# Settling the last chunk ahead of the first expert transposes, and filling TensorE's waits there with matmuls of ones

**Profile.** One profiled execution on the slowest core, in us unless ns is written; L12 is line 12 of the kernel. 1 busy time (PEld: TensorE's weight loads), 2 busy tenths in 40 slices (PEclk: granted clock), 3 DMA queues, 4 the chain that ended last, 5 costly groups with the idle time before them and its releaser, 6 DMA issues.

```text
span 492.2 us, 8012 instructions
## 1 busy us (share of the span) xinstructions
PE 465.8 (95%) x2196; PEld 293.0 (60%) x2197; DVE 238.9 (49%) x667; ACT 169.9 (35%) x309; POOL 154.4 (31%) x299
## 2 busy tenths in 40 slices
PE   5998999989999999979999999999999999999990
PEld 5875444444444545444766666767676767676670
DVE  5883344454445776834688444343434343333330
ACT  1577544443444454412222222222223222222220
POOL 5487322222222110141224342333324242423230
PEclk9999999999999999988999999999999999999996
DMA  8990367767898776489601010101000010101000
GB/s 252 439 428 27 133 267 271 274 258 301 339 443 350 299 266 232 172 296 431 248 22 44 23 44 23 33 16 30 18 29 28 25 32 21 36 21 33 17 13 6
DMA packets 7892, 76.82 MB, mean 156 GB/s; under 512 B 2072, under 2 KB 2110, under 8 KB 4784
## 3 DMA queue, kind: packets, MB, share of 16 engines
q1 hardware_dynamic: 3600, 65.80, 33.1%
q0 software_dynamic: 4256, 10.52, 7.4%
HBM read 70.37 MB, written 7.52 MB: 158 GB/s over the span
## 4 chain that ended last, share of the span: by engine, by line
PE 78%; DVE 9%; DMA 5%; issue 3%; POOL 1%; DVEq 1%; ACT 0%; SPq 0%; POOLq 0%
PE p_agg L661 26%; PE p_agg L778 21%; PE p_y L800 20%; PE p_agg L790 5%; DMA x_sb<-x 3%; DMA x_sb<-x_rows,row_in 2%; PE p_y L694 2%; PE p_T L628 2%; PE p_T L761 1%; DVE xn L888 1%; DVE stats L863 1%; PE p_agg L637 1%; DVE xn L991 1%; DVE mv L870 0%; DVE stats L975 0%
## 5 line engine op out<-in xcount | busy, mean ns | idle before, releaser
L661 PE MATMUL p_agg<-arena 128*128 128x512 f16 x676 | 154.6, 379 | 0.7 <-ACT reuse L519 0.7
L778 PE MATMUL p_agg<-arena,x_sb 128*128 x256 | 118.2, 605 | 1.6 <-ACT x_sb L579 1.1
L800 PE MATMUL p_y<-arena,reuse 128*128 x496 | 117.5, 380 | 0.8 <-DVE reuse L1169 0.6
L800 PEld LDWEIGHTS p_y<-arena,reuse 128*128 128x128 f32 x496 | 91.5, 190 | 24.9 <-issue 15.3
L661 PEld LDWEIGHTS p_agg<-arena 128*128 128x128 bf16 x676 | 64.1, 99 | 69.6 <-ACT reuse L519 1.1
L427 POOL DMA_INDIRECT x_sb<-x_rows,row_in x33 | 34.4, 1043 | 152.8 <-DVE reuse L1195 151.5
L778 PEld LDWEIGHTS p_agg<-arena,x_sb 128*128 128x128 f32 x256 | 47.2, 195 | 49.5 <-issue 49.5
L537 ACT ACTIVATE arena<-arena 128x2688 bf16<-128x2688 uint16 x26 | 63.4, 2439 | 0.5
L1177 DVE COPY reuse<-p_agg 128x512 f32<-128x512 f32 x32 | 22.1, 690 | 62.3 <-PE p_agg L778 62.2
L1190 DVE TENSOR_TENSOR reuse<-p_y,x_sb 128x256 f32<-128x256 f32 x31 | 13.2, 425 | 77.5 <-PE p_y L800 75.2
L566 ACT ACTIVATE reuse<-p_agg,b_now 128x128 f32<-128x128 f32 x124 | 35.4, 368 | 43.0 <-PE p_agg L790 43.0
(11 more groups left out here) (172 smaller groups left out, 400.5 us busy)
## 6 DMA issues: line engine op xcount, KB each, us to landing
arena<-adj SPq DMA_DIRECT2D x13, 3328.0 KB, 11.6
arena<-w_exp SPq DMA_DIRECT2D x8, 2048.0 KB, 10.8
x_rows<-rows POOLq DMA_DIRECT2D x13, 260.0 KB, 5.0
x_sb<-x SPq DMA_DIRECT2D x1, 2304.0 KB, 13.6
x_sb<-x SPq DMA_DIRECT2D x1, 1024.0 KB, 5.2
x_sb<-b SPq DMA_DIRECT2D x1, 1024.0 KB, 13.8
x_sb<-x_rows,row_in POOLq DMA_INDIRECT x33, 2.8
out<-reuse,row_out POOLq DMA_INDIRECT x31, 2.5
```

What stands on the lines that cost most here:

```text
L661: nc.tensor.matmul(p_agg[c % 2][:, j, :], adj_half[c % ADJ_BUFS][:, k, j * P:(j + 1) * P, 1], h_parts[:, k, :, :], start=k == 0, stop=k == ...
L778: last = nc.tensor.matmul(p_h[:, n * 512:(n + 1) * 512], fxT[:, k, :], arena[:, bass.ds(at + (k * HID + n * 512), 512)], start=k == 0, sto ...
L800: last = nc.tensor.matmul(p_y[:, 0:D], hT_sb[:, j, :], arena[:, bass.ds(at + (DK * HID + j * D), D)], start=j == 0, stop=j == HB - 1)
```

**Timings so far.**

| what | us |
|---|---|
| median of 3 runs | 494.48 |
| the profiled execution, its time | 494.0 |
| its span | 492.2 |
| TensorE matmuls busy in it | 465.8 (95%) |
| VectorE busy | 238.9 (49%) |
| ScalarE busy | 169.9 (35%) |
| GpSimd busy | 154.4 (31%) |
| mean granted clock of TensorE | 0.985 |

**Reference program.**

```python
H_ = jnp.einsum('nd,hde->hne', layernorm(x), W)          # projection
x = x + jnp.einsum('nm,hme->hne', adj, H_) + b           # aggregation, heads side by side
xf = layernorm(x)
scores = softmax(xf @ Wg + bg)                           # router
e, sc = argmax(scores), max(scores)                      # per row
x = x + (relu(xf @ W1[e] + b1[e]) @ W2[e] + b2[e]) * sc
```

**Modification.**

`settle` of the last chunk moves ahead of `transpose_fx(0)`. Three groups of matmuls of a 128 x 128 f32 tile of ones, written to columns 384 to 511 of the bank `p_y`, are put in: 13 after `settle`, 9 after the first transposes, 8 after the second ones. An explicit wait for `s_logs`, which `settle` itself holds already, stands ahead of the first group.

```diff
-WARM_START, WARM_PROJECT = 9, 9
+WARM_START, WARM_PROJECT, WARM_GATHER, WARM_FX, WARM_H = 9, 9, 13, 9, 8
...
             again = chunk(CHUNKS - 1)
+            settle(again, CHUNKS - 1)
+            pe.wait_ge(s_logs, CHUNKS - 1)
+            keep_warm(WARM_GATHER, p_y)
             transpose_fx(0)
-            settle(again, CHUNKS - 1)
+            keep_warm(WARM_FX, p_y)
             pe.wait_ge(s_free, CHUNKS + 1)
             hidden(0, weights_at(0))
             transpose_fx(1)
+            keep_warm(WARM_H, p_y)
```

**Estimate beforehand.** At the switch TensorE was taken to be bound by waiting, then VectorE as the nearer bound; transpose_h(0) starts at about 224.4 instead of 226.89 us, so 494.48 - 2.5 = 492.0 us, range 490.8 to 493.9 us.

**After the run.** New time over old: 0.9971, so close to no change.

The changed kernel took 492.96 us (median of 17 runs, 490.9 to 494.3) against 494.25 us before (17 runs): a ratio of 0.9971, 95% interval 0.996 to 0.9982, or 1.3 us less. The profiled execution took 491.76 us, with a span of 490.1 us and a mean granted clock of 0.993.

What follows compares the result with a forecast made beforehand.

Steps and rivals of the forecast that it cites:

- the place of the settling: At the switch: moving the settling brings little itself, since ScalarE's read stands behind the copy of the transposes.
- The clock: First layer of tile 0: ones keep TensorE busy, so it runs at 2.4 GHz, 6.51 - 3.45 = 3.06 us saved.
- The price of the ones: After the second transposes: 8 matmuls of ones, at most 1.06 us by eight transposes of equal size.
- Later stages follow these events and keep the gain: After the switch: the 2.5 us saved by the start of transpose_h(0) stay, giving 492.0 us.
- The collision feared for the first gather: Loads of experts 4 to 7, about 2 us sooner, delay tile 0's gather by 5.94 us: 497.4 us; slower chance 0.09.
- VectorE as the nearer bound: VectorE normalizes tile 1 only at 222.63 to 223.04 us; a first layer to about 222.9 us just fits ahead.

**Why the prediction was right in its number and wrong in its reasons.**

It forecast 492.0 us (490.8 to 493.9) and the kernel took 492.96 us against 494.25 us before. The direction and the range held, and half of the forecast gain came. Little of the path to that number held, so that it came out is in good part luck.

The main cause of the measured gain is the place of the settling, of which the prediction said that it brings little itself. With the ones kept and the move alone undone, the kernel took 494.75 us against 493.93 us for the kernel before beside it (ratio 1.0009, 0.9994 to 1.0024): no gain. The move without ones gave 0.9981 (0.9965 to 0.9997), the whole change 0.9971 (0.996 to 0.9982).

How the place acts was read from single traces. The settling releases the last four weight loads, 8 MB. In the changed kernel they are issued 0.8 us instead of 2.7 us after a fixed mark ahead of the switch (VectorE's read of the logits of the chunk before the last). They are through but for 0.07 MB when the tile loop issues its first gather, that of tile 3, which lands in 2.9 us. With the ones but without the move TensorE passed the switch at the same pace (the hidden rows of tile 1 are transposed at 21.37 and 21.38 us after the mark), but the loads were issued only at 3.9 us. The gather took 5.43 us with 1.34 MB of them still to come, and the six tiles from tile 1 to tile 7 took 53.40 us instead of 50.86 us. A part of these 2.54 us is tile 4's gather, which took 3.63 us after the loads had ended. The early release alone doesn't avoid the collision: with the move and no ones the tile loop started about 1 us sooner, 0.70 MB were left, and the gather took 4.64 us.

The Trainium skill, "Trainium Kernel Development and Optimization", Key Constraints, says that transfers issued from different queues share the same 16 DMA engines and interleave. The trace agrees: the same gather of 128 rows took 2.8 to 2.9 us alone and 3.5 to 6.3 us where it ran beside 0.46 to 1.65 MB of the loads.

Point by point:

- **The clock: right in kind, too large in size.** The ones do hold the clock: it stayed at 1.00 in all five traces of kernels with ones and fell in five of the six without. The first layer took 3.60 us instead of 6.51 us. But 6.51 us was the dearest case. Other executions with TensorE idle at the same place took 5.39 us (three), 5.22 us, and once 3.70 us with the clock at 1.00 and no ones at all. The prediction's term of 3.06 us (6.51 less 3.45 us) came from one trace; over the other executions it is 0.1 to 1.8 us. Nor does the whole time of the kernel before follow its clock: in its 81 runs beside the experiments, the 30 with a mean granted clock of 0.989 or more took 494.24 us in the median, the 28 with 0.985 or less 494.32 us. The Trainium skill, "TensorE: Matmul & The Clock Gate", Part 1, says of the rise of the clock at a kernel's start that the number of matmuls run ahead of it differs between runs of the same kernel. The two traces of the kernel before show the like for the fall (6.51 and 5.39 us).
- **The price of the ones: wrong.** It was taken from eight transposes of equal size, at most 0.13 us each. A matmul of ones took 0.244 us (13 in 3.17 us). The first group held back the first transposes by 1.6 us (3.68 us after the mark, 2.12 us before); the gap from there to the first layer grew by 0.6 us and that from its end to the transposes of the hidden rows by 1.0 us. Together 3.1 us, which is all that the clock gave back: those transposes start 11.35 us after the mark, and 11.15 us before. The trace of before already held such matmuls near its start, 9 in 2.17 us, and would have given the price.
- **"Later stages follow these events and keep the gain": wrong.** With 6, 3 and 2 ones in place of 13, 9 and 8 the switch was 3.0 us shorter up to tile 1, but the six tiles from there took 52.62 us, where 50.9 us are enough if no gather is late, and the kernel took 492.01 us (493.93 us beside it). With the last four weight loads cut to a quarter as well, it took 489.92 us, where the kernel before with that cut took 493.66 us. The full loads end at a time of their own, and a tile loop that starts sooner meets more of them.
- **The collision feared for the first gather did not happen.** The prediction feared that the loads would run into the gather of tile 0. Its rows were normalized 1.69 us after the mark, 1.65 us before. The loads hit the gather of tile 3 instead, and in the changed kernel starting them sooner, with a loop that starts no sooner, is what avoided it.
- **VectorE as the nearer bound: small.** Only with 6, 3 and 2 ones did TensorE wait for it at the second transposes, 0.30 to 0.35 us.

What stays open is the split of the 1.3 us. One trace stands for a program here, and the changed kernel's was 1.2 us faster than its median. With the loads cut in both, the change gained 0.4 us, which the intervals don't resolve. Two other sources of a part aren't ruled out. A gather of tile 4 or 5 took 3.5 to 4.5 us without any load beside it in seven of the eleven traces, each time with a packet of TensorE's instruction queue under way; in the changed kernel's trace the packet fell between two gathers, in the second trace of the kernel before it did not. And the kernel before stood 0.9 to 1.4 us at one settling near 110 us in three of the five traces of its instruction order and not in the other two; in the six traces of kernels with a part of the change it did not. It isn't a property of the program, since the unchanged kernel was traced with and without it; how often it comes was not measured. If three in five were its rate, it would be worth 0.7 us in the mean (an estimate: 3.55 us over five traces).

**What to carry to other kernels.**

Filling a wait to hold the clock pays only if the filler ends in time: price it from the same instruction in the trace, and make it end before what it waits for. Before speeding up one stage, ask which transfers run on a schedule of their own through the next one, since the gain may only move the next stage into them; here the place of the instruction that releases the transfers decided whether there was a gain at all. And a cost seen in one trace, above all that of a fallen clock, should be looked up in a second trace before it is entered as a term.

**What the hardware showed.**

- The clock's fall behind the same two idle stretches (1.4 to 1.7 us and 1.0 to 1.1 us) is not fixed: in five traces in which TensorE's program stood as in the kernel before, the first layer took 6.51, 5.39, 5.39, 5.22 and 3.70 us, against 3.60 us with the clock at 1.00 throughout.
- A 128 x 128 f32 matmul of ones cost 0.244 us (13 in 3.17 us), a transpose of the same size 0.13 us (eight in 1.04 us).
- A gather of 128 rows took 2.8 to 2.9 us alone, and longer the more of the weight loads moved beside it: 3.5 us with 0.46 MB, 5.4 us with 1.34 MB, 6.3 us with 1.65 MB.
- With 8 ones that outlasted the copies ahead of the transposes of the hidden rows, the next layer started 1.31 us after the start of these transposes and TensorE did not stand at "issue" before it; without ones it started 2.0 to 2.1 us after it, having stood 0.5 to 0.6 us, and with 2 ones 2.1 to 2.2 us after it, having stood 0.6 to 0.7 us.
- In seven of seven cases a gather of tile 4 or 5 that was late without a weight load (3.5 to 4.5 us instead of 2.8 to 2.9 us) had a 16 KB packet of the instruction queue under way; when the packet moved, the lateness moved to another tile. Over all gathers behind the loads in the eleven traces the moment counted: where the packet began 1.1 to 1.8 us after the issue of the gather, nine of nine took 3.4 to 4.2 us; where it began before the issue or within 0.3 us of it, none of ten took over 2.9 us; at 2.2 to 2.4 us, one of four was late (4.45 us). That the packet is the cause is not shown.
